# One pair's attention by stationary transposed probabilities, with the order of loads and of last stores changed

**Trace summary.** One profiled execution on the slowest core, in us unless ns is written; L12 is line 12 of the kernel. 1 busy time (PEld: TensorE's weight loads), 2 busy tenths in 40 slices (PEclk: granted clock), 3 DMA queues, 4 the chain that ended last, 5 costly groups with the idle time before them and its releaser, 6 DMA issues.

```text
span 83.1 us, 1636 instructions; the slowest of 8 cores (81.7 to 83.2 us)
## 1 busy us (share of the span) xinstructions
PE 73.4 (88%) x587; PEld 61.0 (73%) x587; DVE 55.0 (66%) x166; ACT 57.3 (69%) x173; POOL 23.7 (28%) x48
## 2 busy tenths in 40 slices
PE   2997999999878789999999999999999989999600
PEld 1322768858646458799899898899999979999500
DVE  2029997995899976454574766676666645978960
ACT  2502491796899976659599869776877789877710
POOL 5006055999998555410005320000000000000000
PEclk9999999999999999999999999999999999999995
DMA  0799995000000000000000000000000000000042
GB/s 0 135 229 269 268 270 203 0 0 0 0 4 4 8 0 0 0 0 0 0 0 8 0 0 0 0 0 0 0 0 8 0 0 0 0 0 0 27 163 63
DMA packets 1884, 3.44 MB, mean 41 GB/s; under 512 B 339, under 2 KB 1494, under 8 KB 1750
## 3 DMA queue, kind: packets, MB, share of 16 engines
q1 hardware_dynamic: 1590, 3.03, 13.1%
q10 hardware_dynamic: 288, 0.33, 1.3%
HBM read 2.84 MB, written 0.52 MB: 40 GB/s over the span
## 4 chain that ended last, share of the span: by engine, by line
PE 51%; ACT 23%; DVE 14%; DMA 6%; issue 2%; DVEq 0%
PE ps L705 11%; PE ps L773 10%; DMA X<-x_in 6%; ACT prob L442 6%; ACT tanh_c L474 4%; PE ps L637 3%; ACT probT L407 3%; ACT gate_i L468 3%; PE ps L671 3%; ACT gate_g L468 3%; PE ps L617 2%; DVE cell L1021 2%; DVE ig L1011 2%; ACT xn L492 2%; PE ps L682 2%
## 5 line engine op out<-in xcount | busy, mean ns | idle before, releaser
L705 PE MATMUL ps<-H,W_lstm 128*128 128x128 f32 (+2 forms) x116 | 18.2, 301 | 0.4 <-DVE H L1029 0.4
L705 PEld LDWEIGHTS ps<-H,W_lstm 128*128 128x128 f32 x116 | 15.9, 191 | 1.3 <-DVE H L1029 0.9
L773 PE MATMUL ps<-h,W_lstm 128*128 128x128 f32 (+2 forms) x96 | 15.3, 303 | 0.0
L773 PEld LDWEIGHTS ps<-h,W_lstm 128*128 128x128 f32 x96 | 13.5, 191 | 0.3
L474 ACT ACTIVATE tanh_c<-cell 128x256 f32<-128x256 f32 (+2 forms) x22 | 7.9, 358 | 5.8 <-DVE cell L1021 3.3
L468 ACT ACTIVATE gate_i<-ps,half_bias 128x256 f32<-128x256 f32 (+2 forms) x22 | 8.9, 405 | 1.7 <-PE ps L773 1.5
L468 ACT ACTIVATE gate_o<-ps,half_bias 128x256 f32<-128x256 f32 (+2 forms) x22 | 9.2, 420 | 0.0
L785 PE MATMUL ps<-warm_bf 128*128 128x512 bf16 x23 | 7.5, 478 | 1.7 <-DVE ones L1042 1.6
L468 ACT ACTIVATE gate_g<-ps,bias 128x256 f32<-128x256 f32 (+2 forms) x22 | 9.0, 408 | 0.0
L322 POOL TENSOR_TENSOR rstd<-veps,minus_half 128x2 f32<-128x2 f32 x8 | 5.7, 713 | 7.8 <-DVE veps L892 7.6
L1032 DVE SCALAR_TENSOR_TENSOR h<-gate_o,tanh_c 128x128 f32<-128x128 f32 (+2 forms) x13 | 4.2, 325 | 4.4 <-ACT tanh_c L474 4.2
(11 more groups left out here) (125 smaller groups left out, 152.7 us busy)
## 6 DMA issues: line engine op xcount, KB each, us to landing
W_lstm<-WihT_in SPq DMA_DIRECT2D x1, 1024.0 KB, 7.9
W_lstm<-WhhT_in SPq DMA_DIRECT2D x1, 768.0 KB, 9.9
out<-prob SPq DMA_DIRECT2D x2, 192.0 KB, 2.1
X<-x_in SPq DMA_DIRECT2D x1, 256.0 KB, 6.1
wqkv<-W_qkv_in ACTq DMA_DIRECT2D x1, 192.0 KB, 5.9
X<-x_in ACTq DMA_DIRECT2D x1, 128.0 KB, 5.2
X<-x_in SPq DMA_DIRECT2D x1, 128.0 KB, 5.0
adj_both<-adj_in SPq DMA_DIRECT2D x1, 128.0 KB, 5.6
```

The source lines that it names most:

```text
L705: l = mm(as_tokens(gate_sums_of(it, gate), it), W_lstm[:, 0, it.p - 1, gate * P:(gate + 1) * P], tokens(it), start=True, stop=it.first)
L773: mm(gate_sums_of(it, gate), W_lstm[:, 1, it.p - 1, gate * P:(gate + 1) * P], before(h2, it), start=False, stop=True).then_inc(gate_sums, 1)
```

**Starting point.**

| What | Value |
| --- | --- |
| time, median of 3 executions | 84.89 us (84.7 to 85.22) |
| profiled execution, its own time | 84.99 us |
| its span on the slowest core | 83.1 us (cores 81.7 to 83.2) |
| busy: TensorE, ScalarE, VectorE, GpSimd | 73.4, 57.3, 55.0, 23.7 us |
| issue to landing: first quarter of x; second quarter; adj; x of group 1 | 5.0; 5.2; 5.6; 6.1 us on the page's core (5.3 and 5.8 us for the last two on core 3) |
| bg's three issues on the SyncE queue | from 2.13 us, 1.11 us together |
| first transposes of the normalized x on TensorE | at 8.33 us |
| first pair: product with v; oT copy; transpose back | 22.21 us, 0.64 us; 22.93 us, 0.42 us; 23.41 us, 0.44 us |

**Computes.**

```python
h = relu(layernorm(x));  q, k, v = split(h @ W)            # 4 heads of 32
scores = q @ k.T / sqrt(32) + where(adj == 0, -inf, 0)
x = x + softmax(scores) @ v
h = relu(layernorm(x))
h = relu(adj @ (h @ Wg0 + bg0));  h = relu(adj @ (h @ Wg1 + bg1))
for p in 1..4:                                             # windows of p tokens
    last = lstm_last(Wih[p-1], Whh[p-1], bias, windows(h, p))
    h[:, p-1::p] = last
x = x + h
```

**Patch.** The first pair of group 0 no longer goes through oT. Its transposed probabilities are the stationary operand, and v with two columns of ones per head (34 columns instead of 32) is moved, so that the output comes untransposed, with the row sums in column 32 of each head; VectorE takes the reciprocal there and scales in PSUM. GpSimd no longer sums that pair's rows; it fills v_sb with ones at the start. For all pairs v_sb has the stride of 34 columns. On the SyncE queue adj and group 1's x are issued after bg. At the end, group 0's last residual stands ahead of the last state of group 1, and group 0's last store ahead of group 1's.

```diff
@@ -56,6 +56,7 @@
     P = 128
     assert N == P and D == P
     HD = D // HEADS
+    VC = HD + 2
     SCALE = float(HD) ** -0.5
     GB = B // GROUPS
     GT = GB * N
@@ -131,7 +132,7 @@
         hT_lo = by_group("hT_lo", [P, GT], F32R)
         qT = by_group("qT", [P, GT])
         kT = by_group("kT", [P, GT])
-        v_sb = by_group("v_sb", [P, GT])
+        v_sb = by_group("v_sb", [P, GB, HEADS, VC])
         oT = by_group("oT", [P, GT])
         prob = by_group("prob", [P, 2, HEADS * PB, N])
         probT = by_group("probT", [P, 2, HEADS * PB, N])
@@ -172,7 +173,7 @@
         PRE_T, PRE_Q, PRE_K, PRE_V = 4, 5, 6, 7
         PAIR_T, PAIR_QK, SUMS = (PRE_T, PRE_V), (PRE_Q, PRE_K), 3
         V_BANK = (PRE_V, S0[1])
-        ON_GPSIMD = ((0, 0), (0, 1), (1, 0))
+        ON_GPSIMD, DIRECT, COLUMNS = ((0, 1), (1, 0)), ((0, 0),), ((0, 1), (1, 0), (1, 1))
 
         x_loaded = [sem(f"x{g}_loaded") for g in range(GROUPS)]
         x_half_loaded = sem("x0_second_half_loaded")
@@ -180,7 +181,7 @@
         bias_loaded, bg_loaded = sem("bias_loaded"), sem("bg_loaded")
         lstm_w_loaded = [sem("wih_loaded"), sem("whh_loaded")]
         bg_zeroed, pool_chain, consts = sem("bg_zeroed"), sem("pool_chain"), sem("consts")
-        ones_set, mask_ready = sem("ones_set"), sem("mask_ready")
+        ones_set, mask_ready, v_ones = sem("ones_set"), sem("mask_ready"), sem("v_ones")
         sums_done, sums_hi, sums_ready, bg_hi, bg_ready = (
             sem(n) for n in ("sums_done", "sums_hi", "sums_ready", "bg_hi", "bg_ready"))
         wqk_hi_ready, wqk_ready = sem("wqk_hi_ready"), sem("wqk_ready")
@@ -277,6 +278,13 @@
         def pair_banks(g, half):
             return ps[:, S0[g] + 2 * half:S0[g] + 2 * half + 2, :].rearrange("p k (c n) -> p (k c) n", n=N)
 
+        def by_head(T):
+            return T.rearrange("p (b h d) -> p b h d", b=GB, h=HEADS)
+
+        def direct_out(g, half):
+
+            return ps[:, S0[g] + 2 * half + 1, 0:PB * HEADS * VC].rearrange("p (b h e) -> p b h e", b=PB, h=HEADS)
+
         def oT_bank(g, half):
             return ps[:, S0[g] + 2 * half, 0:PB * N]
 
@@ -286,11 +294,11 @@
         @block.sync
         def _(sp):
             sp.dma_start(X[:, 0:GB // 2], x[:, 0:GB // 2]).then_inc(x_loaded[0], 16)
-            sp.dma_start(adj_both[:], adj).then_inc(adj_loaded, 16)
-            sp.dma_start(xg(1), x[:, GB:B, :]).then_inc(x_loaded[1], 16)
             sp.wait_ge(bg_zeroed, 1)
             for row in range(0, ROWS, PART):
                 sp.dma_start(bg_rows[row:row + 1], bg).then_inc(bg_loaded, 16)
+            sp.dma_start(adj_both[:], adj).then_inc(adj_loaded, 16)
+            sp.dma_start(xg(1), x[:, GB:B, :]).then_inc(x_loaded[1], 16)
             sp.dma_start(lstm_b_sb[:], lstm_b).then_inc(bias_loaded, 16)
             sp.dma_start(wg[:], Wg).then_inc(graph_w_loaded, 16)
             sp.dma_start(W_lstm[:, 0], WihT).then_inc(lstm_w_loaded[0], 16)
@@ -298,7 +306,7 @@
             for g in range(GROUPS):
                 sp.wait_ge(out_early[g], Q - 1)
                 sp.dma_start(out[:, g, 0:Q - 1], out_sb[:, g, 0:Q - 1]).then_inc(out_stored, 16)
-            for g in reversed(range(GROUPS)):
+            for g in range(GROUPS):
                 sp.wait_ge(out_last[g], 1)
                 sp.dma_start(out[:, g, Q - 1], out_sb[:, g, Q - 1]).then_inc(out_stored, 16)
             sp.wait_ge(out_stored, 16 * 2 * GROUPS)
@@ -314,6 +322,8 @@
             pool.wait_ge(pool_chain, 3)
             g_.tensor_copy(ident_bf[:], ident[:]).then_inc(consts, 1)
             g_.memset(bg_rows[:], 0.0).then_inc(bg_zeroed, 1)
+            for g in range(GROUPS):
+                g_.memset(v_sb[g][:], 1.0).then_inc(v_ones, 1)
 
             def rsqrt(layer, g, half):
 
@@ -378,7 +388,6 @@
                 g_.tensor_tensor(sum_16[g][:, half], sum_32[:, :, 0:N // 8], sum_32[:, :, N // 8:N // 4], ALU.add)\
                     .then_inc(sum_16_ready, 1)
 
-            sum_rows(0, 0)
             sum_rows(0, 1)
             sum_rows(1, 0)
             scale_and_shift(0, 0)
@@ -432,13 +441,14 @@
                 a_.activation(hT[1][:], ps[:, PRE_T, :], ACT.Relu).then_inc(hT_ready, 1)
 
             def read_v():
-                read(v_sb[0][:], ps[:, PRE_V, :], v_done, 1, v_ready[0])
+                act.wait_ge(v_ones, 1)
+                read(v_sb[0][:, :, :, 0:HD], by_head(ps[:, PRE_V, :]), v_done, 1, v_ready[0])
 
             def exp(g, half, bank):
 
                 act.wait_ge(rmin_ready, 2 * g + half + 1)
                 for c in range(bank * 2 * PB, (bank + 1) * 2 * PB):
-                    total = None if (g, half) in ON_GPSIMD else row_sum[g][:, half, c:c + 1]
+                    total = None if (g, half) in ON_GPSIMD + DIRECT else row_sum[g][:, half, c:c + 1]
                     l = a_.activation(prob[g][:, half, c, :], pair_banks(g, half)[:, c, :], ACT.Exp,
                                       bias=rmin[g][:, half, c:c + 1], scale=-1.0, accum_out=total)
                 l.then_inc(exp_ready[g][half], 1)
@@ -452,7 +462,7 @@
                 read(probT[g][:, half], pair_banks(g, half), probT_done, 2 * g + half + 1, probT_ready[g][half])
 
             def read_oT(half):
-                read(part(oT[1], half), oT_bank(1, half), oT_done, 3 + half, oT_ready[1])
+                read(part(oT[1], half), oT_bank(1, half), oT_done, COLUMNS.index((1, half)) + 1, oT_ready[1])
 
             def gates(it, some=None):
 
@@ -652,13 +662,22 @@
                 for n, b in enumerate(pair(half)):
                     for h in range(HEADS):
                         l = mm(oT_bank(g, half)[h * HD:(h + 1) * HD, n * N:(n + 1) * N],
-                               v_sb[g][:, b * D + h * HD:b * D + (h + 1) * HD], probT[g][:, half, h * PB + n, :],
+                               v_sb[g][:, b, h, 0:HD], probT[g][:, half, h * PB + n, :],
                                start=True, stop=True)
                 l.then_inc(oT_done, 1)
 
+            def attend_direct(g, half):
+
+                pe.wait_ge(probT_ready[g][half], 1)
+                for n, b in enumerate(pair(half)):
+                    for h in range(HEADS):
+                        l = mm(direct_out(g, half)[:, n, h, :], probT[g][:, half, h * PB + n, :], v_sb[g][:, b, h, :],
+                               start=True, stop=True)
+                l.then_inc(o_done, 1)
+
             def attend_back(g, half):
 
-                pe.wait_ge(oT_ready[g], half + 1)
+                pe.wait_ge(oT_ready[g], [k for k in COLUMNS if k[0] == g].index((g, half)) + 1)
                 for n, b in enumerate(pair(half)):
                     l = nc.tensor.transpose(att_bank(g, half)[:, n * D:(n + 1) * D], oT[g][:, b * N:(b + 1) * N],
                                             ident[:])
@@ -824,8 +843,7 @@
             transpose_prob(0, 0, 1)
             transpose_prob(0, 1, 0)
             transpose_prob(0, 1, 1)
-            attend(0, 0)
-            attend_back(0, 0)
+            attend_direct(0, 0)
             warm(3)
             transpose_prob(1, 0, 0)
             attend(0, 1)
@@ -934,15 +952,16 @@
                 v_.tensor_copy(kT[1][:], ps[:, PRE_K, :]).then_inc(k_ready[1], 1)
 
             def read_v():
+                dve.wait_ge(v_ones, 2)
                 dve.wait_ge(v_done, 2)
-                v_.tensor_copy(v_sb[1][:], ps[:, PRE_T, :]).then_inc(v_ready[1], 1)
+                v_.tensor_copy(v_sb[1][:, :, :, 0:HD], by_head(ps[:, PRE_T, :])).then_inc(v_ready[1], 1)
 
             def read_probT(g, half):
                 dve.wait_ge(probT_done, 2 * g + half + 1)
                 v_.tensor_copy(probT[g][:, half], pair_banks(g, half)).then_inc(probT_ready[g][half], 1)
 
             def read_oT(half):
-                dve.wait_ge(oT_done, half + 1)
+                dve.wait_ge(oT_done, COLUMNS.index((0, half)) + 1)
                 v_.tensor_copy(part(oT[0], half), oT_bank(0, half)).then_inc(oT_ready[0], 1)
 
             def reciprocals(g, half):
@@ -955,6 +974,16 @@
                     dve.wait_ge(exp_ready[g][half], 2)
                 v_.reciprocal(rec[g][:, half], row_sum[g][:, half]).then_inc(rec_ready[g][half], 1)
 
+            def scale_direct(g, half):
+
+                dve.wait_ge(o_done, 2 * g + half + 1)
+                total = rec[g][:, half].rearrange("p (b h) -> p b h", b=PB)
+                att = direct_out(g, half)[:, :, :, 0:HD]
+                v_.reciprocal(total, direct_out(g, half)[:, :, :, HD]).then_inc(rec_ready[g][half], 1)
+                dve.wait_ge(rec_ready[g][half], 1)
+                v_.tensor_tensor(att, att, total.unsqueeze(3).to_broadcast([P, PB, HEADS, HD]), ALU.mult)\
+                    .then_inc(att_ready, 1)
+
             def scale_att(g, half):
 
                 dve.wait_ge(o_done, 2 * g + half + 1)
@@ -967,9 +996,10 @@
             def residual(g, half):
 
                 dve.wait_ge(att_ready, 2 * g + half + 1)
-                v_.tensor_tensor(xg(g)[:, pair_at(half)], xg(g)[:, pair_at(half)],
```

(12 more changed lines are left out.)

**Effect.** Run time stayed within half a per cent, down by 0.33%.

| | before | after |
| --- | --- | --- |
| time, median of 20 executions each | 85.08 us | 84.74 us |
| ratio of the times | | 0.9967, 95% interval 0.9952 to 0.9981 |
| profiled execution, its own time | 84.99 us | 84.52 us |
| span of its slowest core | 83.2 us | 82.3 us |
| spans of its cores | 81.7 to 83.2 us | 81.5 to 82.3 us |

The kernel is 0.3% faster. Executions in a slower state of the chip (over 86 us; three of the 20 before) are left out of every ratio and mean here. The span shrank by 0.9 us in the profiled executions, their time by 0.47 us, the medians by 0.34 us: part of what the span lost is not gone from the time. The experiments come back to this.

A forecast was written before the change was run, and what follows sets the result against it. It took TensorE's warm products to limit the start, ScalarE's chain to set the middle and the last store's issue the end: 84.9 - 0.3 (start) - 0 (middle) - 0.2 (end) = 84.4 us, range 83.6 to 85.3 us.

The forecast's parts named there:

- the middle: First pair's attention, 22.21 to 23.85 us before: ScalarE's chain keeps its order and number, so the gain is taken as 0.
- start: Kernel start: bg's issues go first, x's first quarters land 0.2 to 0.8 us sooner, transposes come forward; 0.3 us taken.
- end: Last stores: group 0's residual goes ahead, the last issue moves from 80.78 us to about 80.6 us; 0.2 us less.
- freed VectorE time: Middle: first pair's copy, back-transpose and gpsimd sums go, freeing VectorE for 0.9 us, while the chain there is ScalarE's.
- the direct product hides: Middle: 16 full loads at 0.06 to 0.11 us, 1.0 to 1.8 us, against 1.64 us between old start and end.
- TensorE's list of 18 warm products: Start: first warm stretch ends near 5.6 us, second takes 2.20 us; transposes at 8.33 us gain at most 0.5 us.
- The strongest way to the other side: Start: group 1's x lands at 9.5 us, behind its 9.17 us reader; with dear direct product 85.5 us; over 1% slower 0.17.

**Why the prediction was right in direction and short in size.**

The direction was right and the time, 84.74 us, lies in the range of 83.6 to 85.3 us, but half a microsecond was forecast and 0.34 us came. The step that failed is the middle, the attention part, which was taken as 0. The sum by longest spans and outside time, from the parts run alone: loads -0.32 us; stores -0.33 us; attention -0.33 (a shorter closing wait) + 0.14 (the path) + 0.45 (outside the span) = +0.26 us; together -0.39 us. That the time still lies in the range is in part luck: start and end gave 0.65 us and not the 0.5 us forecast, and that hid half of what the middle cost.

- **The main cause** of the measured gain is the order of the loads and of the last stores: with these two alone the kernel had a ratio of 0.9926, and with either alone 0.9956 and 0.9966. The main cause of its smallness is the attention part, which by itself had a ratio of 1.0019 and takes the whole to 0.9967.
- **Middle: nothing was forecast, +0.26 us measured for the attention part.** That ScalarE's chain of exponentials (4.86 us) and copies (1.84 us) sets the pace, so that the freed VectorE time and the missing transpose back give nothing, was right, and so was that the direct product hides, though its 1.97 us lie above the 1.0 to 1.8 us allowed for it. (The freed VectorE time was put at 0.9 us; a copy of 0.42 us and a reduction of 0.27 us went, and the reciprocal of 0.2 us stayed.) Two costs outside that stretch were not in the sum. First, v's readers wait for the memset of ones as well as for the product; the second semaphore took 0.14 us on the path, and with the waits moved to where the engines idle it was gone (69.99 to 69.86 us). The memset was over by 3.1 us, v was read after 14 us; the wait itself cost. Second, GpSimd lost the first pair's three additions, and the time outside the recorded span went from 1.82 to 2.27 us; with the three put back for no use it was 1.81 us. What gave 0.33 us back, a closing wait of 0.2 instead of 0.5 us, was not foreseen either. It is a gap between GpSimd's last two semaphore instructions, 0.41 to 0.44 us in the four kernels without the attention part and 0.08 us in the four with it. It is neither the missing additions nor the place of the waits for the ones, as it is the same with these put back or moved; which other edit makes it was not isolated.
- **Start: 0.3 us forecast, 0.32 us measured (0.37 us by the ratio).** The prediction let TensorE's list of 18 warm products cap the gain at 0.5 us. A cap is there, but a nearer one: on the slowest core after, x came 2.1 us sooner than on the slowest before, and the first transposes 0.09 us sooner. The 0.5 us took over the 2.20 us that nine of these products had needed behind a late x; with x early the 18 ran in one piece and took 6.85 us, not 4.02 + 2.20 us, because most of them still took 0.43 us each. Two cores of the kernel before were held by such a list already (6.94 us, transposes at 8.32 us). So the size was met and the reason was off, which is luck: the gain was argued on one core. With the loads moved alone the mean core hardly got faster (82.50 to 82.46 us), the slowest of eight did (83.24 to 82.92 us), in the mean of executions. In the whole change the start's share is 0.25 us: the longest span fell by 0.78 us, of which the end had 0.67 us, while the path grew by 0.14 us.
- **End: 0.2 us forecast, 0.33 us measured in the span, 0.29 us in the time.** The second issue came sooner by 0.22 us after the last tanh, as worked out. The rest is behind it: the last store landed 1.7 us after its issue before and 1.6 us after it now, on every core. That the first store no longer stands in its way, as it is issued 0.62 us ahead instead of 0.37 us, is the likely reason, but was not isolated.
- **The strongest way to the other side**, group 1's x landing after its reader, did not reach the slowest core: there it landed 3.8 us after its issue, not 5.8 us, and was read at 7.40 us, after a wait of 0.29 us that held nothing up. It did happen on the core that started first: x landed 4.5 us after its issue, its reader waited 0.45 us until 8.01 us, and that core's middle took 70.49 us instead of 70.0 us. As this core had started 1.4 us ahead of the slowest, the time did not show it. The Trainium skill, "DMA: Bandwidth & Descriptors", section "Latency and other measured facts", says that a lighter load on the memory makes a transfer's fixed cost smaller. The traces point the same way, with 5.8 us where five transfers were issued within a microsecond and 3.8 us where three of them had gone ahead, but they do not separate the fixed cost from the time that the transfers share.

Open: what the device does in the 0.45 us outside the span. The trace records nothing there. That three operations more or fewer in GpSimd's list decide on it is shown, and not how.

**What to carry to other kernels.**

A metric that takes the slowest of several cores pays for the spread of the first transfers, and little for their mean: read the start of all cores, and ask of each what ended it. A new semaphore can cost its waiters even where it was set long ago (0.14 us here); put the wait where the engine idles anyway. Compare the change of the span with the change of the time before giving credit to a shorter end: a part can leave the span and come back outside of it, and only a run with that part alone tells.

**What the runs showed of the hardware that was not expected.**

- Three fewer GpSimd instructions in the middle of the kernel cost 0.45 us outside the recorded span (2.25 to 2.33 us in all three kernels without them, 1.81 to 1.84 us in all five with them, the kernel before among them).
- A second semaphore on a reader, already set, took 0.07 us at VectorE (0.02 us of its queue and 0.05 us of issue); with the one at ScalarE the path was 0.14 us longer, and with both waits moved it was as before.
- The span's close, behind the landing of the last store, took 0.72 to 0.75 us in the four kernels without the attention part and 0.39 us in the four with it, on every core; the difference is a gap of GpSimd between two semaphore instructions.
- A warm product (512 columns) takes 0.43 us at first and 0.22 us later, which is its 512 columns at 1.2 and at 2.4 GHz, while the profile's granted clock reads 1.00 in both. The change comes at another moment on each core, at 4.4 us on core 6 and at 7.4 us on core 5 of the same execution, both after products that ran back to back since 1.55 us.
- The same 128 KB of x took 2.9 to 4.6 us to land on the eight cores of one execution, all of which issue it at the same moment of their span.
